# Stacks of q and k loaded in 24-row transfers without a leading broadcast, in two parts by heads

## The diff under test

q_stack and k_stack are loaded in transfers of 24 rows of 4 KB (eight heads) that read 24 rows of DRAM spaced 8 KB apart, with no repeated dimension in the source. Each stack takes three transfers for heads 0 to 7 and three for heads 8 to 15, with a semaphore for each part, and TensorE waits for the first part before head 0 and for the second before head 8. So that 24 rows that lie one after another can serve k's three blocks, k_dram now has five slots (parts 0, 1, 2, 0, 1), and the save of k is two transfers; the block n of k's stack reads slots n, n+1, n+2 and every block of q's stack reads parts 0, 1, 2. The stack of the relative positions is ordered in the same way, with as many transfers as before. For the attention with a = 0 both parts of q are loaded before k is saved; for the others the order is q and k of the first part, then q and k of the second.

```diff
--- before.py
+++ after.py
@@ -54,6 +54,7 @@
 HEADS, DH = 16, 8
 PARTS = 3
 STACK = PARTS * PARTS * DH
+KSLOTS = 2 * PARTS - 1
 SCALE = DH ** -0.5
 MASKED = -1e9 / SCALE
 CAUSAL = -1e30
@@ -298,7 +299,8 @@
         R, O = bank[0:3], bank[3]
         H, Y, M = bank[4:6], bank[6], bank[7]
 
-        q_dram, k_dram = (dram(n, (RUNS, PARTS, P, SEQ), BF16) for n in ("q_dram", "k_dram"))
+        q_dram = dram("q_dram", (RUNS, PARTS, P, SEQ), BF16)
+        k_dram = dram("k_dram", (RUNS, KSLOTS, P, SEQ), BF16)
         er_dram = dram("er_parts_dram", (PARTS, DH, SEQ), BF16)
         g0_dram = dram("g0_dram", (PAIR * HEADS, P, P), F32)
         g1_dram = dram("g1_dram", (PAIR * HEADS, P, SEQ), F32)
@@ -329,7 +331,7 @@
         q_split, k_split, v_ready = sem("q_split"), sem("k_split"), sem("v_ready")
         q_saved, k_saved = sem("q_saved"), sem("k_saved")
 
-        q_stacked, k_stacked = ([sem(f"{n}_stacked_{run}") for run in range(RUNS)] for n in ("q", "k"))
+        q_stacked, k_stacked = ([[sem(f"{n}_stacked_{g}_{run}") for run in range(RUNS)] for g in range(2)] for n in ("q", "k"))
 
         qk, scored, exped, ptT = sem("qk"), sem("scored"), sem("exped"), sem("ptT")
         pt_act, pt_dve, pv = sem("pt_act"), sem("pt_dve"), sem("pv")
@@ -398,35 +400,49 @@
                 sp.dma_start(er_dram.rearrange("j d l -> d j l"), er_parts).then_inc(er_saved, 16)
                 sp.wait_ge(er_saved, 16)
                 for n in range(PARTS * PARTS):
-                    sp.dma_start(er_stack[DH * n:DH * n + DH, :], er_dram[n // PARTS]).then_inc(er_loaded, 16)
-
-            def save_parts(run, b, split, parts, to, saved):
-                sp.wait_ge(split, run + 1)
-                sp.dma_start(to[run].rearrange("j p t -> p j t"), parts[:, :, SEQ * b:SEQ * (b + 1)]).then_inc(saved, 16)
-
-            def stack_q(run, b):
+                    part = (n % PARTS + n // PARTS) % PARTS
+                    sp.dma_start(er_stack[DH * n:DH * n + DH, :], er_dram[part]).then_inc(er_loaded, 16)
+
+            def save_q(run, b):
+                sp.wait_ge(q_split, run + 1)
+                sp.dma_start(q_dram[run].rearrange("j p t -> p j t"), q_parts[:, :, SEQ * b:SEQ * (b + 1)]).then_inc(q_saved, 16)
+
+            def save_k(run, b):
+
+                sp.wait_ge(k_split, run + 1)
+                for lo, parts in ((0, PARTS), (PARTS, PARTS - 1)):
+                    sp.dma_start(k_dram[run, lo:lo + parts].rearrange("j p t -> p j t"),
+                                 k_parts[:, 0:parts, SEQ * b:SEQ * (b + 1)]).then_inc(k_saved, 16)
+
+            def rows24(d, slots, run, first, g):
+
+                return bass.AP(tensor=d.tensor, offset=(run * slots + first) * P * SEQ + g * HEADS * SEQ // 2,
+                               ap=[[HEADS * SEQ, PARTS * DH], [1, HEADS * SEQ // 2]])
+
+            def stack_q(run, b, g):
 
                 sp.wait_ge(q_saved, 16 * (run + 1))
-                src = bass.AP(tensor=q_dram.tensor, offset=run * PARTS * P * SEQ,
-                              ap=[[0, PARTS], [HEADS * SEQ, PARTS * DH], [1, HEADS * SEQ]])
-                sp.dma_start(q_stack[:, b], src).then_inc(q_stacked[run], 16)
-
-            def stack_k(run, b):
-
-                sp.wait_ge(k_saved, 16 * (run + 1))
-                for j in range(PARTS):
-                    src = bass.AP(tensor=k_dram.tensor, offset=(run * PARTS + j) * P * SEQ,
-                                  ap=[[0, PARTS], [HEADS * SEQ, DH], [1, HEADS * SEQ]])
-                    sp.dma_start(k_stack[PARTS * DH * j:PARTS * DH * (j + 1), b], src).then_inc(k_stacked[run], 16)
+                for n in range(PARTS):
+                    sp.dma_start(q_stack[PARTS * DH * n:PARTS * DH * (n + 1), b, 8 * g:8 * g + 8],
+                                 rows24(q_dram, PARTS, run, 0, g)).then_inc(q_stacked[g][run], 16)
+
+            def stack_k(run, b, g):
+
+                sp.wait_ge(k_saved, 32 * (run + 1))
+                for n in range(PARTS):
+                    sp.dma_start(k_stack[PARTS * DH * n:PARTS * DH * (n + 1), b, 8 * g:8 * g + 8],
+                                 rows24(k_dram, KSLOTS, run, n, g)).then_inc(k_stacked[g][run], 16)
 
             def stacks(run, b, a):
-                save_parts(run, b, q_split, q_parts, q_dram, q_saved)
+                save_q(run, b)
                 if a == 0:
-                    stack_q(run, b)
-                save_parts(run, b, k_split, k_parts, k_dram, k_saved)
-                if a:
-                    stack_q(run, b)
-                stack_k(run, b)
+                    stack_q(run, b, 0)
+                    stack_q(run, b, 1)
+                save_k(run, b)
+                for g in range(2):
+                    if a:
+                        stack_q(run, b, g)
+                    stack_k(run, b, g)
 
             def save_g(w):
 
@@ -612,7 +628,7 @@
                 for n, (full, parts, c, ready, saved) in enumerate((
                         (qf, q_parts, COL_BQ, q_full, q_saved), (kf, k_parts, COL_BK, k_full, k_saved))):
                     if run:
-                        act.wait_ge(saved, 16 * run)
+                        act.wait_ge(saved, (16, 32)[n] * run)
                     for dst in (cols_of(full, b), parts[:, 0, SEQ * b:SEQ * (b + 1)]):
                         t.done(act.activation(dst, R[0][:, SEQ * n:SEQ * (n + 1)], ACT.Identity,
                                               bias=col[:, c + a:c + a + 1]), ready)
@@ -796,7 +812,7 @@
 
             def relative(n, b, h, projection):
 
-                pe.wait_ge(q_stacked[projection], 16)
+                pe.wait_ge(q_stacked[h // 8][projection], 16 * PARTS)
                 free(M)
                 for half, (lo, hi) in enumerate(((128, 256), (0, 256))):
                     c0, c1 = score_cols(0, half)
@@ -807,9 +823,10 @@
 
             def unit(run, b, a, u, projection):
                 m = HEADS * run + u
+                if u in (0, 8):
+                    pe.wait_ge(q_stacked[u // 8][projection], 16 * PARTS)
+                    pe.wait_ge(k_stacked[u // 8][projection], 16 * PARTS)
                 if u == 0:
-                    pe.wait_ge(q_stacked[projection], 16)
-                    pe.wait_ge(k_stacked[projection], 16 * PARTS)
                     pe.wait_ge(v_ready, projection + 1)
                 if u < HEADS:
                     bank_ = score_bank(m)
```

## The program it belongs to

```python
def _L0_xattn_ref(query, key, value, Wq, bq, Wk, bk, Wv, bv, Er):
    q = (jnp.einsum('bsd,ed->bse', query, Wq) + bq).reshape(B, S, H, dh).transpose(0, 2, 1, 3)
    k = (jnp.einsum('bsd,ed->bse', key, Wk) + bk).reshape(B, S, H, dh).transpose(0, 2, 1, 3)
    v = ...
    QEr = jnp.einsum('bhsd,ld->bhsl', q, Er_s)
    Srel = _skew(QEr)
    QK = jnp.einsum('bhsd,bhtd->bhst', q, k)
    attn = (QK + Srel) / math.sqrt(dh)
    attn = softmax(where(causal, attn, -inf))
    out = jnp.einsum('bhst,bhtd->bhsd', attn, v)

x = x + _L0_xattn_ref(_layernorm(x), ctx, ctx, ...)       # a = 0 in the kernel
x = x + _L0_ffn_ref(_layernorm(x), ...)                   # m0
x = x + _L1_xattn_ref(_layernorm(x), ctx, masks, ...)     # a = 1, a = 2, feed-forward
x = x + _L1_ffn_ref(_layernorm(x), ...)                   # m1
```

## The kernel as it stood

| what | before |
|---|---|
| time, median of 3 runs | 1687.63 us (1684.52 to 1691.11) |
| span of the profiled execution | 1688.4 us |
| mean granted TensorE clock | 0.803 |
| busy: PE / weight loads / DVE / ACT / POOL | 1105.1 / 772.2 / 894.7 / 840.8 / 171.3 us |
| DMA: bytes, mean rate | 105.13 MB, 62 GB/s |
| q_stack loads | 24 transfers of 576.0 KB |
| k_stack loads | 72 transfers of 192.0 KB |
| saves q_dram / k_dram, issue to landing | 2.1 / 2.6 us median, 24 transfers of 192.0 KB each |

### Profiler output for the unedited kernel

The page is one execution under the profiler, slowest core; times in us unless marked ns, Lnnn a source line. Parts: engine busy times, 40 slices in busy tenths (PEclk is TensorE's granted clock), DMA queues, the critical chain, the costliest instruction groups (busy, mean ns, idle before and its releaser), DMA issues. The chain is left out here.

```text
span 1688.4 us, 22070 instructions
## 1 busy us (share of the span) xinstructions
PE 1105.1 (65%) x6496; PEld 772.2 (46%) x6496; DVE 894.7 (53%) x3414; ACT 840.8 (50%) x2110; POOL 171.3 (10%) x256
## 2 busy tenths in 40 slices
PE   1477586765688586673777869566477766767465
PEld 0255364443456355452454637434354644644243
DVE  2254554665663473673674455556467346258355
ACT  1436454554553563562663655544375365356353
POOL 3001000020120100011011100001002010000101
PEclk9979797886878778796787879777588787978777
DMA  4614101012402401102321510100241240010100
GB/s 162 205 75 147 55 1 49 27 32 86 130 23 94 132 1 38 38 1 66 118 66 48 156 43 9 40 29 17 76 145 34 84 129 13 36 40 1 36 6 4
DMA packets 104079, 105.13 MB, mean 62 GB/s; under 512 B 5272, under 2 KB 99728, under 8 KB 100112
## 3 DMA queue, kind: packets, MB, share of 16 engines
q1 hardware_dynamic: 103952, 103.61, 19.0%
HBM read 67.92 MB, written 35.66 MB: 61 GB/s over the span
## 5 line engine op out<-in xcount | busy, mean ns | idle before, releaser
L644 ACT ACTIVATE p_s<-sc_s,nmax 128x256 f32<-128x256 f32 (+1 forms) x768 | 326.4, 482 | 266.2 <-DVE nmax L1089 263.7
L1089 DVE CUSTOM_DVE_ANT_0 sc_s<-bank,mbias,nsc 128x256 f32<-128x256 f32 x512 | 223.5, 479 | 249.5 <-PE bank L819 241.6
L834 PE MATMUL bank<-idt,p_s 128*128 128x128 f32 x1408 | 283.9, 332 | 71.5 <-DVE nmax L1089 50.0
L819 PE MATMUL bank<-k_stack,q_stack 72*128 72x256 bf16 (+1 forms) x768 | 175.9, 326 | 196.8 <-issue 95.1
L834 PEld LDWEIGHTS bank<-idt,p_s 128*128 128x128 f32 x1408 | 200.9, 171 | 134.9 <-issue 87.5
L819 PEld LDWEIGHTS bank<-k_stack,q_stack 72*128 72x128 bf16 x768 | 84.2, 119 | 242.4 <-issue 207.9
L1233 DVE TENSOR_TENSOR hid<-hid,bank 128x1024 f32<-128x1024 f32 x64 | 78.1, 1221 | 165.4 <-PE bank L903 120.3
L1089 DVE CUSTOM_DVE_ANT_0 sc_s<-bank,rel 128x128 f32<-128x128 f32 (+1 forms) x256 | 80.5, 354 | 125.1 <-POOL rel L535 63.2
L911 PE MATMUL bank<-xT,w_s 128*128 128x256 f32 x512 | 141.1, 425 | 0.1
L636 ACT ACTIVATE pT<-bank 128x512 f32<-128x512 f32 (+1 forms) x192 | 107.5, 560 | 51.0 <-PE bank L834 48.8
L919 PE MATMUL bank<-hid,w_s 128*128 128x256 f32 x512 | 128.9, 397 | 6.0 <-DVE hid L1233 6.0
(11 more groups left out here) (153 smaller groups left out, 1521.8 us busy)
## 6 DMA issues: line engine op xcount, KB each, us to landing
g_dram<-g_out SPq DMA_DIRECT2D x64, 256.0 KB, 2.6
rel<-g_dram SPq DMA_DIRECT2D x32, 512.0 KB, 4.0
q_stack<-q_dram SPq DMA_DIRECT2D x24, 576.0 KB
k_stack<-k_dram SPq DMA_DIRECT2D x72, 192.0 KB
g_dram<-g_out SPq DMA_DIRECT2D x64, 128.0 KB, 2.2
rel<-g_dram SPq DMA_DIRECT2D x32, 256.0 KB, 2.8
q_dram<-q_parts SPq DMA_DIRECT2D x24, 192.0 KB, 2.1
k_dram<-k_parts SPq DMA_DIRECT2D x24, 192.0 KB, 2.6
```

The source lines that it names most:

```text
L644: t.done(act.activation(p_s[:, m % 3, lo:hi], sc_s[:, m % 3, lo:hi], ACT.Exp, bias=nmax[:, u, half:half + 1], scale=-1.0), exped)
L819: ins = pe.matmul(bank_[:, lo:hi], q_stack[:, b, u, P * half:P * (half + 1)], k_stack[:, b, u, 0:hi - lo], start=True, stop=True)
L834: ins = pe.transpose(bank_[:, to:to + P], p_s[:, e % 3, lo:lo + P], idt[:, :])
L1089: ins = v.tensor_tensor_reduce(sc_s[:, m % 3, lo:hi], score_bank(m)[:, lo:hi], add, scale, BIG, ALU.add, ALU.min, nmax[:, u, half:half + 1])
```

## A guess before measuring

Loading of the stacks was taken to bound the kernel in fifteen or more of 24 projections. Savings of 160, 25 and some 15 us, less some 10, made about 190 us, so 1495 us, range 1455 to 1555.

## Timing with the edit

Change in run time: -12.4%.

The changed kernel takes 1477.72 us (median of four runs, 1471.22 to 1487.96), against 1686.89 us before in the same series: a ratio of 0.8759, with a 95% interval of 0.8717 to 0.8801. The profiled executions span 1480.4 us and 1688.4 us, and the mean granted TensorE clock rose from 0.803 to 0.842.

The account below looks back on a forecast made before the run.

Parts of the forecast that it names:

- the loads would spread over eight engines or more: Loads of the q and k stacks: without the broadcast, 24 rows should spread over eight engines or more, not three.
- the first scores would need only half of the bytes: Score matmuls: same stack bytes, first scores need only half; scores of the case shown start near 580, not 590.
- the leading broadcast: Source of the stack loads: its leading broadcast of 3 shares each transfer among three engines only, DMA share 0.19, 79 GB/s.
- each of the 16 waits before the first scores: TensorE waiting for the stacks before the first scores: 16 waits shrink by about 10 us, 160 us in all.
- the issuing of the first half of both stacks: Issuing the first half costs 4.3 us at k's 0.71 us an issue, partly under k's save.
- the 30.3 us in which the relative products waited for q: TensorE's waits for q before the relative products: 25 of 30 us go.
- The term that was too large: First pass: some 15 us go where writes of the relative products queue behind k's slow load.
- 10 us of give-back: Taken off the gain: some 10 us given back to saves, issuing and other chains.
- The rival that was named: Stack loads: each 24-row transfer lands on one engine at 26 GB/s, first half 22 us, about 1770 us; slower, chance 0.03.

## Afterwards

### Why the prediction was right

The forecast was 1495 us with a range of 1455 to 1555; the time is 1477.72 us. It said that TensorE stands still while the stacks are loaded by three of the 16 DMA engines, that the loads would spread over eight engines or more, and that the first scores would need only half of the bytes. That mechanism was right; of the sizes in its sum one was too large, one too small and one was left out.

**The main cause.** The loads of the q and k stacks were confined to about three of the 16 DMA engines by the leading dimension of 3 in their source, and now run on about twelve. TensorE, which stood still for them in all 16 projections of the second layer, waits 12.1 us for them in place of 186.3, on average 11 us less in each. In a load the DMA share was 0.19 at 79 GB/s and is 0.70 to 0.77 at 204 to 211 GB/s. With the 3 moved out of the leading place alone, the rows of 8 KB, the repeated read of q and the wait for the whole stack kept, the kernel took 1509.34 us instead of 1688.22: 179 of the 210 us. Putting a leading 3 back into the changed kernel, with no repeat at all, brought the share back to 0.19 and the time to 1619.41 us. The forecast had blamed the leading broadcast, from the share alone. The three engines were right; but the broadcast does harm only as an outermost dimension of size 3.

The Trainium skill, on the page "DMA: Bandwidth & Descriptors", section "Why a DMA increments its semaphore by 16 and not by 1", says that a DMA runs on the largest number of engines up to 16 that divides the slowest dimension of both access patterns. The traces agree: 3 gives a share of 0.19 (3/16 is 0.1875), k's loads with 8 outermost 0.50 (8/16), and 24 gives 0.70 to 0.77 (12/16 is 0.75).

**The halves.** Alone, on three engines, they took the kernel to 1604.72 us, 83.5 us less; with the loads spread but the stacks waited for whole it took 1506.02 us, so on top of the spread they are worth 28 us. The two parts shorten the same wait, so their gains do not add: 179 + 83.5 is 262, and both together give 210.

**The terms of the sum.** These groups of the profile, before and after, carry the account (count, busy us and mean ns, idle time of PE before them and its largest releaser):

```profile
L819 PE MATMUL bank<-k_stack,q_stack 72*128 72x256 bf16 (+1 forms) x768 | 175.9, 326 | 196.8 <-issue 95.1
L803 PE MATMUL bank<-er_stack,q_stack 72*128 72x128 bf16 (+1 forms) x256 | 50.8, 288 | 103.3 <-ACT g_out L626 47.1
L834 PE MATMUL bank<-idt,p_s 128*128 128x128 f32 x1408 | 283.9, 332 | 71.5 <-DVE nmax L1089 50.0
```

```profile
L836 PE MATMUL bank<-k_stack,q_stack 72*128 72x256 bf16 (+1 forms) x768 | 166.5, 311 | 26.3 <-ACT k_parts L633 12.3
L819 PE MATMUL bank<-er_stack,q_stack 72*128 72x128 bf16 (+1 forms) x256 | 50.0, 285 | 62.9 <-ACT g_out L642 43.7
L851 PE MATMUL bank<-idt,p_s 128*128 128x128 f32 x1408 | 274.9, 324 | 93.9 <-DVE nmax L1106 55.6
```

The forecast took 10 us off each of the 16 waits before the first scores, 160 us in all; the idle time before the score matmuls (L819, now L836) fell by 170.5 us. It had priced the issuing of the first half of both stacks at 4.3 us, six transfers at the old 0.71 us each; in a projection of the changed kernel they took 1.81 and 1.10 us, 2.9 together. Of the 30.3 us in which the relative products waited for q, 25 were to go, and all of it went. In all about 190 us were to go, which leaves 1498 us and not quite the 1495 that was written; the time fell by 209.

**The term that was too large.** About 15 us were to go in the first pass, where the writes of the relative products were thought to queue behind k's three-engine load. The wait for them, before and after:

```profile
54.94 0.48 PE L803 MATMUL bank<-er_stack,q_stack 72*128 72x128 bf16 x2 [15.59 <-ACT g_out L626]
44.74 0.48 PE L819 MATMUL bank<-er_stack,q_stack 72*128 72x128 bf16 x2 [12.01 <-ACT g_out L642]
```

It fell by 3.6 us. The matmul behind it starts 10.2 us earlier, but 6.6 of these come from another wait, for the first stack of q, which fell from 14.39 to 7.77 us. In the kernel before, the window of the wait for the writes reads

```profile
34.80:52.00 17.20, 1.91 (x8) 0.55 (x8) 0.00 (x0) 1.94 (x4) 0.00 (x0) 1.00 0.68 192
```

A share of 0.68 cannot be the three engines of k's load alone: a 2048 KB load of weights is issued in that stretch, at 36.99 us, just ahead of those writes, and in the changed kernel it still is, at 32.40 us. The loads of the stacks have a part in it all the same: the wait is 8.06 us with the loads spread and no halves, and 17.98 us with the halves on three engines. How much of it the weights cost was not measured.

**What was given back, and what came on top.** Idle time of PE before the transposes of p (L834, now L851) grew by 22.4 us: with the stops gone, PE waits 55.6 us for the row maxima of VectorE where it was 50.0, and 37.2 us for the exponentials of ScalarE where it was 20.3. Against that PE's busy time fell from 1105.1 to 1081.1 us with the same 6496 instructions:

```profile
PE 1081.1 (73%) x6496; PEld 757.3 (51%) x6496; DVE 897.8 (61%) x3414; ACT 840.1 (57%) x2110; POOL 172.4 (12%) x256
```

The mean granted clock rose from 0.803 to 0.842. In one projection the link can be read: in the kernel before, the first six score matmuls after an idle stretch of 11.71 us ran at a granted clock of 0.50, the 1.2 GHz level, and took 1.44 us; in the changed kernel the same six, without an idle stretch, ran at 1.00, the 2.4 GHz level, and took 0.82 us. The windows around them (the clock is the third number from the end):

```profile
590.10:591.60 1.50, 1.44 (x6) 0.72 (x6) 0.85 (x5) 0.26 (x1) 0.00 (x0) 0.50 0.00 0
517.20:518.10 0.90, 0.89 (x8) 0.56 (x6) 0.59 (x3) 0.00 (x0) 0.00 (x0) 1.00 0.79 164
```

Not every projection gains this: in the last one of the changed kernel the first six still take 1.44 us. The score matmuls have 9.4 of the 24.0 us; how much of the rest is the clock's was not worked out. The forecast had counted 10 us of give-back and nothing for the clock. The give-back of 22.4 us and the 24.0 us of busy time nearly cancel, and that part of the good fit is luck.

The account of the profiled spans, 1688.4 to 1480.4 us: -170.5 (scores), -40.4 (idle before the relative products, 103.3 to 62.9), +22.4 (transposes of p), -24.0 (PE busy), which is -212.5 against -208.0 measured.

**The rival that was named.** The kernel was to end slower, at about 1770 us, if each transfer of 24 rows landed on a single engine, because the first half alone would then take 22 us. With a share of 0.70 in the load and the first scores 6.9 us after q's first issue, it is out.

**What stays.** The last projection has no other stream to hide under. Its wait fell from 22.59 us, and the 10.14 us that are left are nearly all of the 12.1 us still spent waiting for the stacks:

```profile
1400.74 1.44 PE L836 MATMUL bank<-k_stack,q_stack 72*128 72x256 bf16 x6 [10.14 <-DMA k_stack<-k_dram]
```

Its loads are issued from 1395.33 on, 4.7 us after PE fell idle, so about half of what is left is the splitting into parts and the save to DRAM ahead of them.

### What to carry to other kernels

When engines stand still and the DMA share sits at a fixed low fraction, compare it with the size of the outermost dimension over 16: here 0.19 was 3/16, and reordering the dimensions of the sources, with the same bytes and as many transfers, was worth 179 of 1688 us. Splitting a load so that its consumer starts on the first part is worth most when the load is slow, but then the second part also holds up the next transfers: on three engines the halves removed 111 us of waits for k and gained only 83.5 us, and one save of q's parts, 2.1 us to landing by the median, was waited for some 12 us behind such a second part. Price two parts of a change that shorten one wait together, not as a sum.

### What the runs showed of the hardware that was not expected

Four times the engines did not give four times the rate. At a share of 0.19 the loads move 79 GB/s, about 26 GB/s for each of three engines; at 0.50 they move 150, about 19 for each of eight; at 0.70 to 0.77 they move 204 to 211, about 17 for each of twelve, in windows that hold part of a save as well. With the save landed, it is 182 GB/s at 0.76 in the changed kernel, and 178 at 0.77 with rows of 8 KB and no halves, about 15 for each of twelve. Why an engine moves less when more take part was not tested. It fits that the time hardly tells eight engines for k from twelve: with the spread and no halves the kernel took 1509.34 us in the one form and 1506.02 in the other, though the two differ in more than that.

The time that SyncE takes to issue a transfer followed the form of the source and not its bytes. Two rows of k_stack loads, the first of the changed kernel with a leading 3 put back, the second of the changed kernel without the halves (shortest, median and longest in ns, first and last start):

```profile
L433 SPq DMA_DIRECT2D k_stack<-k_dram x144: 682/683/714, 35.8 to 1534.0; - x144
```

```profile
L433 SPq DMA_DIRECT2D k_stack<-k_dram x72: 289/364/372, 30.2 to 1417.8; - x72
```

The first is a source of three dimensions, 24 rows of 4 KB each; the second is a source of two dimensions, 24 rows of 8 KB: twice the bytes are issued in about half the time, 364 against 683 ns. In the kernel that only moves the 3 inside, with sources still of three dimensions, k's issue took a median of 652 ns at half of the engines. That fewer engines make an issue slow is not borne out: q's load, one transfer of 72 rows in three dimensions, took 722 ns before on three engines, and in that kernel, in a window with a share of 0.66, which is more than half of the engines,

```profile
L414 SPq DMA_DIRECT2D q_stack<-q_dram x24: 787/794/838, 24.2 to 1418.8; - x24
```

That leaves the number of dimensions or something else in the form of the source; no run changed the number of dimensions alone.
